# Layer 0's front: scores and router logits in one product, transposed values, row-tiled attention, four consecutive tokens per partition

### What does this kernel compute?

```python
# x (4, 512, 128), ctx_768 (4, 32, 96), all float32
x = x + xattn0(layernorm(x), ctx)      # one head, 32 keys: softmax((z Wq + bq)(ctx Wk + bk)^T / sqrt(128)) (ctx Wv + bv)
x = x + moe0(layernorm(x))             # logits = z Wg, top 2 of 8 experts, softmax of the two values times alpha;
                                       # each expert: layernorm again with its own weight and bias, 128 -> 512, gelu, 512 -> 128
x = x + xattn1(layernorm(x), ctx)      # 16 heads of 8, clip, softmax, NaN guard, Wo, bo
z = layernorm(x)
x = x + z + moe1(z)                    # router silu(z rw1 + rb1) rw2 + rb2, top 2 of 8 experts with silu
```

### What was edited?

The key map of each batch gets the eight columns of the centred router weights, so that one product of 40 columns gives scores and the tokens' part of the logits, which VectorE keeps and adds later; the products `logits_of_x` go. The values are made once, transposed, with their bias added by ScalarE at eviction, and are turned back by transposes; the products `values` of layer 0 and those of one bias row go. The weighted sum uses four products of 32 rows per batch, each into a bank of its own, in place of one with block-diagonal values. The second pair's inverse square roots move from GpSimd (where they stood between the scatters) to a square root on ScalarE and a reciprocal on VectorE; the function table of the experts is touched right after it. The gates are computed from a tanh in place of an exponential in both layers. A partition holds four consecutive tokens of a batch in place of tokens 128 apart, in the load of x, the loads of the experts' output and the store. The zero products are placed anew: 8 ahead of the probabilities, 2, 16 and 20 around the ranks, 45 ahead of the experts. Some column and DMA orders change with it.

```diff
-        x_dram = a["x"].rearrange("b (t p) d -> p (b t) d", p=P)
-        out_dram = out.rearrange("b (t p) d -> p (b t) d", p=P)
+        x_dram = a["x"].rearrange("b (p t) d -> p b t d", p=P)
...
-                    sp.dma_start(back[:, b, 0, :, :], src.rearrange("(t p) d -> p t d", p=P)).then_inc(sem(f"back_{b}"), 16)
+                    sp.dma_start(back[:, b, 0, :, :], src.rearrange("(p t) d -> p t d", p=P)).then_inc(sem(f"back_{b}"), 16)
...
-            power_a(1, 0, TP)
+            power_a(1, 0, TB)
+            power_a(2, TB, TP)
...
             power_r0(2, 1, 2)
-            scatter_rows(0, 0, 0, TB)
-            power_r0(3, 2, 4)
-            for b in range(1, BATCHES):
+            for b in range(BATCHES):
                 scatter_rows(0, b, 0, TB)
             scatter_ffn(0)
...
+                pe.wait_ge(sem("wg_ready"), 1)
                 for t in range(TB):
                     n = TB * b + t
-                    m = mm(bank[2 + b // 2][:, KEYS * (n % TP):KEYS * (n % TP + 1)], xT_all[:, n, :], key_map[:, KEYS * b:KEYS * (b + 1)], start=True, stop=True)
+                    m = mm(bank[2 + b // 2][:, KE * (n % TP):KE * (n % TP + 1)], xT_all[:, n, :], key_map[:, b, :], start=True, stop=True)
...
-                pe.wait_ge(sem("bk_loaded"), 16)
-                pe.wait_ge(sem("ones_ready"), 1)
                 pe.wait_ge(sem("ctxT_ready"), 1)
-                mm(bank[5][:, 0:P], wk[0][:, :], ctxT[:, :], start=True, stop=False)
-                mm(bank[5][:, 0:P], bias_row[0:1, 3, :], ones_f[0:1, :], start=False, stop=True).then_inc(sem("k_ready"), 1)
+                mm(bank[5][:, 0:P], wk[0][:, :], ctxT[:, :], start=True, stop=True).then_inc(sem("k_ready"), 1)
+                warm_up(2, bank[2])
+                pe.wait_ge(sem("wg_loaded"), 16)
+                mm(bank[6][:, 0:E], centre[:, :], wg[:, :], start=True, stop=True).then_inc(sem("wg_done"), 1)
                 turn_x0(0)
                 pe.wait_ge(sem("wqT_ready"), 1)
                 pe.wait_ge(sem("kT_ready"), 1)
...
                 pe.wait_ge(sem("bq_wide_ready"), 1)
                 mm(bank[5][:, P:2 * P], bq_wide[:, :], kT[:, 0, :], start=True, stop=True).then_inc(sem("key_bias_done"), 1)
                 turn_x0(1)
+                pe.wait_ge(sem("wv_loaded"), 16)
+                mm(bank[3][:, P:2 * P], wv[0][:, :], ctxT[:, :], start=True, stop=True).then_inc(sem("vT_done"), 1)
+                warm_up(2, bank[7])
                 scores0(0)
-                pe.wait_ge(sem("bv_loaded"), 16)
-                pe.wait_ge(sem("wv_loaded"), 16)
-                mm(bank[3][:, 2 * P:3 * P], wv[0][:, :], ctxT[:, :], start=True, stop=False)
-                mm(bank[3][:, 2 * P:3 * P], bias_row[0:1, 0, :], ones_f[0:1, :], start=False, stop=True)
-                pe.wait_ge(sem("wg_loaded"), 16)
-                mm(bank[3][:, 3 * P:3 * P + E], centre[:, :], wg[:, :], start=True, stop=True).then_inc(sem("values_done"), 1)
                 scores0(1)
-                pe.wait_ge(sem("ctxT_ready"), 2)
-                values(0, bank[7])
                 turn_x0(2)
                 pe.wait_ge(sem("vT_ready"), 1)
-                pe.wait_ge(sem("wg_ready"), 1)
+                pe.wait_ge(sem("key_bias_ready"), 1)
                 for b in range(BATCHES):
-                    m = mm(bank[5][:, 2 * P + E * b:2 * P + E * (b + 1)], vT_wide[:, b, :], wg_centred[:, :], start=True, stop=True)
-                m.then_inc(sem("vw_done"), 1)
+                    mm(bank[5][:, 2 * P + E * b:2 * P + E * (b + 1)], vT_wide[:, b, :], key_map[:, b, KEYS:], start=True, stop=True)
+                for b in range(BATCHES):
+                    m = nc.tensor.transpose(bank[7][:, D * b:D * (b + 1)], vT_wide[:, b, :], ident[:, :])
+                m.then_inc(sem("v_ready"), 1)
                 turn_x0(3)
                 pe.wait_ge(sem("small_loaded"), 16 * N_SMALL_DMAS)
-                pe.wait_ge(sem("xT_copied0"), 3)
-                nc.tensor.transpose(bank[0][:, 0:N_SMALL], small_rows[:, :], ident[0:N_SMALL, 0:N_SMALL]).then_inc(sem("cols_turned"), 1)
-            def logits_of_x(i):
-                got = bank[(6, 1)[i]]
-                mm(got[:, 0:TP * E], nothing[:, :], nothing[:, 0:TP * E], start=True, stop=False)
-                for n in range(TP):
-                    mm(got[:, E * n:E * (n + 1)], xT_all[:, TP * i + n, :], wg_centred[:, :], start=False, stop=False)
+                nc.tensor.transpose(bank[6][:, 0:N_SMALL], small_rows[:, :], ident[0:N_SMALL, 0:N_SMALL]).then_inc(sem("cols_turned"), 1)
+                scores0(2)
+                scores0(3)
+                pe.wait_ge(sem("v_sb_ready"), 1)
...
-                pe.wait_ge(sem("vw_wide_ready"), 1)
+                pe.wait_ge(sem("cols_ready"), 1)
...
-            def attend0(b):
-                pe.wait_ge(sem("v_wide_ready"), 1)
-                if b >= 2:
-                    pe.wait_ge(sem("attended0"), b - 1)
-                mm(bank[4 + b % 2][:, :], probsT[:, b, :], v_wide[:, b, :, :].rearrange("p t d -> p (t d)"), start=True, stop=True)\
-                    .then_inc(sem("att_done"), 1)
+            def attend0(i):
+                if i > 0:
+                    pe.wait_ge(sem("attended0"), i)
+                for b in groups(0)[i]:
+                    for t in range(TB):
+                        p = slice(KEYS * t, KEYS * (t + 1))
+                        m = mm(bank[ATTENDED0[t]][:, D * (b % 2):D * (b % 2 + 1)], probsT[p, b, :], v_sb[p, b, :], start=True, stop=True)
...
-            idle = bank[7]
-            for i, (b0, b1) in enumerate(groups(0)):
-                logits_of_x(i)
-                pe.wait_ge(sem("v_wide_ready"), 1)
-                warm_up(5, idle)
+            for i in range(PAIRS):
+                warm_up(8, bank[1 + i])
                 turn_probs0(i)
+                if i == 0:
+                    warm_up(2, bank[1])
                 logits_of_attention(i)
-                attend0(b0)
-                attend0(b1)
-                if i == 0:
-                    scores0(2)
-                    scores0(3)
-                warm_up(8, idle)
+                attend0(i)
+                warm_up((16, 20)[i], bank[2])
                 rank(0, i)
-            warm_up(16, idle)
+            warm_up(45, bank[2])
...
-            act.dma_start(bias_row[0:1, 3, :], vec(a["L0_xattn_bk"])).then_inc(sem("bk_loaded"), 16)
-            act.dma_start(x_sb[:, TB:2 * TB, :], x_dram[:, TB:2 * TB, :]).then_inc(sem("x_loaded_1"), 16)
-            act.dma_start(bq_col[:, :], a["L0_xattn_bq"].rearrange("(p o) -> p o", o=1)).then_inc(sem("bq_loaded"), 16)
-            act.dma_start(bias_row[0:1, 0, :], vec(a["L0_xattn_bv"])).then_inc(sem("bv_loaded"), 16)
+            for n, name in enumerate(["bk", "bq"]):
+                act.dma_start(bias_col[:, n:n + 1], a[f"L0_xattn_{name}"].rearrange("(p o) -> p o", o=1)).then_inc(sem(f"{name}_loaded"), 16)
             act.dma_start(wg[:, :], a["L0_ffn_Wg"]).then_inc(sem("wg_loaded"), 16)
-            act.dma_start(x_sb[:, 3 * TB:, :], x_dram[:, 3 * TB:, :]).then_inc(sem("x_loaded_3"), 16)
+            act.dma_start(x_sb[:, TB:2 * TB, :], x_dram[:, 1, :, :]).then_inc(sem("x_loaded_1"), 16)
+            act.dma_start(bias_col[:, 2:3], a["L0_xattn_bv"].rearrange("(p o) -> p o", o=1)).then_inc(sem("bv_loaded"), 16)
+            act.dma_start(x_sb[:, 3 * TB:, :], x_dram[:, 3, :, :]).then_inc(sem("x_loaded_3"), 16)
...
-            def spread_v_wide():
-                act.wait_ge(sem("v_cleared"), 1)
+            def widen_vT():
+                act.wait_ge(sem("bv_loaded"), 16)
+                act.wait_ge(sem("vT_done"), 1)
+                s.activation(vT_wide[:, :, :].rearrange("p b (g k) -> p b g k", g=GROUP),
+                             bank[3][:, P:2 * P].rearrange("p (b k) -> p b k", b=BATCHES).unsqueeze(2).broadcast_to([P, BATCHES, GROUP, KEYS]),
+                             ACT.Identity, bias=bias_col[:, 2:3]).then_inc(sem("vT_ready"), 1)
+            def copy_v():
                 act.wait_ge(sem("v_ready"), 1)
+                act.wait_ge(sem("vw_cleared"), 1)
                 for r in range(GROUP):
                     p = slice(KEYS * r, KEYS * (r + 1))
-                    m = s.copy(v_wide[p, :, r, :], bank[7][p, :].rearrange("p (b d) -> p b d", b=BATCHES))
-                m.then_inc(sem("v_wide_ready"), 1)
-            def spread_vw_wide():
-                act.wait_ge(sem("vw_done"), 1)
-                for r in range(GROUP):
-                    p = slice(KEYS * r, KEYS * (r + 1))
-                    m = s.copy(vw_wide[p, :, r, :], bank[5][p, 2 * P:2 * P + BATCHES * E].rearrange("p (b e) -> p b e", b=BATCHES))
-                m.then_inc(sem("vw_wide_ready"), 1)
+                    s.copy(vw_wide[p, :, r, :], bank[5][p, 2 * P:2 * P + BATCHES * E].rearrange("p (b e) -> p b e", b=BATCHES))
+                s.copy(v_sb[:, :, :].rearrange("p b d -> p (b d)"), bank[7][:, :]).then_inc(sem("v_sb_ready"), 1)
...
```

(155 more changed lines are left out.)

51 lines of the change are left out of this document (20 added, 31 removed).

### Where does the old version spend its time?

The page is one execution under the profiler, slowest core; times in us unless marked ns, Lnnn a source line. Parts: engine busy times, 40 slices in busy tenths (PEclk is TensorE's granted clock), DMA queues, the critical chain, the costliest instruction groups (busy, mean ns, idle before and its releaser), DMA issues.

```text
span 370.4 us, 7610 instructions
## 1 busy us (share of the span) xinstructions
PE 304.7 (82%) x2031; PEld 244.5 (66%) x2031; DVE 254.8 (69%) x832; ACT 177.6 (48%) x393; POOL 177.1 (48%) x190
## 2 busy tenths in 40 slices
PE   7998777299999999677888999985649999999900
PEld 4775522299999999423556666542339999999900
DVE  4326768577777776166988676888866777777635
ACT  3040502367776776302557671465525666666500
POOL 4223377777765555761100000347777765555520
PEclk9557566589999999879899999999868999999975
DMA  5990011344233201499000000001144333320148
GB/s 157 309 234 2 15 44 45 80 107 119 88 104 94 65 28 36 118 348 270 2 0 3 0 3 0 0 25 44 59 103 110 104 87 100 79 53 22 39 105 236
DMA packets 39353, 31.82 MB, mean 86 GB/s; under 512 B 5528, under 2 KB 33144, under 8 KB 39312
## 3 DMA queue, kind: packets, MB, share of 16 engines
q1 hardware_dynamic: 29052, 20.10, 20.7%
q0 software_dynamic: 4544, 8.54, 6.9%
q10 hardware_dynamic: 5716, 2.69, 2.8%
HBM read 20.52 MB, written 11.70 MB: 87 GB/s over the span
## 4 chain that ended last, share of the span: by engine, by line
PE 61%; DVE 17%; DMA 6%; POOL 5%; issue 5%; ACT 3%; SPq 1%; ACTq 0%; DVEq 0%; POOLq 0%
PE bank L650 20%; PE bank L662 18%; POOL sent L432 4%; DMA back<-contrib 3%; PE bank L690 3%; PE bank L707 3%; PE bank L473 2%; PE bank L640 2%; PE bank L681 2%; ACT nan_junk L952 1%; PE bank L760 1%; DVE sc L1367 1%; PE bank L757 1%; PE bank L485 1%; DMA x_sb<-in_x 1%
## 5 line engine op out<-in xcount | busy, mean ns | idle before, releaser
L420 POOL DMA_INDIRECT contrib<-y_out,xs x78 | 80.8, 1036 | 51.2 <-ACT y_out L929 42.4
L650 PE MATMUL bank<-xT,staged 128*128 128x128 f32 x624 | 86.0, 283 | 2.2 <-DVE staged L1297 2.2
L662 PE MATMUL bank<-w,hid 128*128 x624 | 83.7, 278 | 1.3 <-ACT hid L924 1.3
L650 PEld LDWEIGHTS bank<-xT,staged 128*128 128x128 f32 x624 | 79.3, 199 | 2.6 <-issue 2.6
L662 PEld LDWEIGHTS bank<-w,hid 128*128 128x128 f32 x624 | 76.8, 194 | 1.7 <-issue 1.6
L1307 DVE TENSOR_TENSOR hid<-bank,staged 128x512 f32<-128x512 f32 x78 | 53.9, 692 | 34.8 <-PE bank L650 34.1
L432 POOL DMA_INDIRECT sent<-row,slot x64 | 62.7, 980 | 31.1 <-issue 17.8
L924 ACT ACTIVATE hid<-hid 128x512 f32<-128x512 f32 x78 | 49.2, 630 | 38.9 <-DVE hid L1307 33.7
L473 PE MATMUL bank<-nothing 128*128 128x512 bf16 x139 | 44.5, 464 | 4.6 <-POOL back L439 3.5
L1297 DVE COPY staged<-table 128x646 f32 (+1 forms) x78 | 41.3, 529 | 8.8 <-issue 4.5
L929 ACT ACTIVATE y_out<-y_raw,xs 128x128 f32<-128x128 f32 x78 | 31.3, 401 | 17.1 <-DVE y_raw L1317 11.0
(11 more groups left out here) (232 smaller groups left out, 420.7 us busy)
## 6 DMA issues: line engine op xcount, KB each, us to landing
xs<-sent SPq DMA_DIRECT2D x78, 66.0 KB, 2.0
table<-in_L_ffn_fc_w SPq DMA_DIRECT2D x1, 2048.0 KB, 8.7
back<-contrib SPq DMA_DIRECT2D x8, 256.0 KB, 5.5
back<-contrib ACTq DMA_DIRECT2D x8, 256.0 KB, 6.4
table<-in_L_ffn_we SPq DMA_DIRECT2D x1, 2048.0 KB, 12.7
contrib<-y_out,xs POOLq DMA_INDIRECT x78
sent<-pad_tile SPq DMA_DIRECT2D x18, 66.0 KB
sent<-row,slot POOLq DMA_INDIRECT x64, 2.3
```

Of the source, the lines that this page charges most:

```text
L420: pool.indirect_dma_start(out=contrib[l], out_offset=bass.IndirectOffsetOnAxis(ap=xs[:, j, AT_DEST:AT_DEST + 1].bitcast(I32), axis=0), in_ ...
L650: m = mm(bank[2 + h][:, P * f:P * (f + 1)], staged[:, j % STAGED, P * f:P * (f + 1)], xT[:, h, :], start=True, stop=True)
L662: m = mm(bank[4 + h][:, 0:D], hid[:, h, P * f:P * (f + 1)], w2[:, one(e), f, :].rearrange("p o d -> p (o d)"), start=(f == 0), stop=(f == ...
```

### How fast was the old version?

| | |
|---|---|
| time, median of 3 | 372.44 us |
| profiled execution | 372.18 us, span 370.4 us |
| busy: PE, DVE, ACT, POOL | 304.7 (82%), 254.8 (69%), 177.6 (48%), 177.1 (48%) us |
| chain that ended last | PE 61%, DVE 17%, DMA 6%, POOL 5%, issue 5%, ACT 3% |
| granted TensorE clock, 15 to 30 us / 38 to 50 / 50 to 72 / 72 to 146 | 0.50 / 0.52 / 0.66 / 0.97 |
| DVE busy in 50 to 72 us | 18.42 of 22 us |
| POOL busy in 50 to 72 us | 16.37 of 22 us |

### What was expected?

Taken to bound: the first 72 us, where every step waits for the one before, then VectorE binding. 372.4 - 6.3 (4.5 front, 1.5 loads and store, 0.3 table loads) = 366.1 us; 8 times in 10 between 362.6 and 369.6.

### Did it help?

New time over old: 0.9558, so faster.

The kernel before took 371.36 us (median of 4, 370.25 to 373.35), the changed one 354.29 us (median of 4, 353.8 to 358.5): ratio 0.9558, 95% interval 0.9506 to 0.9609, 17.1 us less. Its profiled execution took 353.8 us, span 352.0 us against 370.4. Executions of one kernel differ by several microseconds here, and so does their granted clock; medians are of all executions, ratios leave the disturbed ones out, and a moment read from a trace is that of its one profiled execution.

The account below looks back on a forecast made before the run.

Parts of the forecast that it names:

- the first term: Front, up to the experts' first second-half product: 4.5 us gained together.
- I estimate 2 us for the first pair: TensorE before the first attention: removed logits and value products, less zero products, transposes and a wait, gain 2 us.
- As much for the second pair: Second pair in the front: another 2 us gained, so the scatters start earlier.
- The 4 us of the scatters: Sixteen indirect scatters before the experts: with the inverse square roots off their queue they end about 4 us earlier.
- VectorE then binds: After the scatters: VectorE stages the first weights at 68.5 instead of 70.6 us, first product 3.1 us earlier.
- The 1.4 us that zero products up to the experts were to give the experts' first products: Experts' start: zero products up to there and a function table loaded before gain 1.4 us by the first second-half product.
- The forecast's way to a slower kernel: Ahead of the experts: clock stays low, 45 zero products take 19 us, about 374.5 us; slower by over 1%: 0.04.
- "1.5 us" for the two loads of the experts' output and the store: Loads of the experts' output, twice on the path, and the store: pieces grow fourfold, 1.5 us gained for all three.
- 0.3 us for table loads in layer 1's router: Layer 1's router: saved function table loads gain 0.3 us.
- stay as they are: The experts' 39 tiles and layer 1's attention: no change in time.

Follow-up runs that it names:

- TensorE's part alone: Kernel before without the tokens' logits, layer 0's value products and one-row bias products, plus two early pairs of zero products: 362.1 us, ratio 0.9719.

### Why was the prediction wrong, step by step?

The forecast was 6.3 us less (366.1 us, range 362.6 to 369.6); measured were 17.1. The direction was right, the size of the first term was not.

**The main cause** is that TensorE lost products from a stretch that it bounded at half clock, so that the first attention was added 12.0 us earlier, at 18.8 us instead of 30.8. In the kernel before TensorE ran at 1.2 GHz from 8 us to about 31 us. From the first scores to the first attention that kernel took 17.0 us, TensorE all but always busy; after the change that stretch is 8.0 us (10.8 to 18.8), at 2.4 GHz. The removed products held 7.4 us of the old stretch: 4.0 for the values with their one-row bias product, 3.4 for the tokens' logits. With these and the other bias products of one row left out of the kernel before and four zero products put in early, nothing else changed, the first attention was added at 20.6 us and the time was 362.1 us against 371.8. The clock still fell at 12 us in that kernel, so these 10.2 us don't need a clock that stays full: they are about the old lengths of the products, 7.4 us, and the 2.5 us that the four early zero products were worth alone. The other way round, with the removed products put back into the changed kernel, the clock fell at 12 us and the attention was added at 30.4 us in the profiled execution.

**"I estimate 2 us for the first pair" was the step that failed:** what TensorE would gain before the first attention. It was 12.0. The products to be removed were listed at their right length, 3.56 and about 4 us, but most of it was then given back for new zero products, transposes and a wait, at half clock, the clock of the old rows. In the changed kernel they ran at full clock: eight zero products took 1.90 us, the transposes of the values 0.63. The forecast also had no term for the first scores, which at 2.4 GHz were ready 3.0 us earlier. The clock was treated as a property of the stretch and not as something that the change could move.

**"As much for the second pair"** passed the same lead on, at the wrong size: the second pair's attention came 12.75 us earlier, the 12.0 of the first and 0.75 of its own.

**The 4 us of the scatters came as foretold.** The inverse square roots between them had cost about 4 us; without them the sixteenth scatter started at 49.5 us instead of 65.5, 12.1 us of that by the earlier start and 3.9 by the gap that closed. The gap paid only 0.9 us, at the step from the staged weights to the first product (2.03 us before, 1.11 after), since VectorE then binds, as was forecast: its first weights were staged 13.2 us earlier, the lead that it got from the first attention and 1.2 us more.

**The 1.4 us that zero products up to the experts were to give the experts' first products** didn't come: from the first product to the first second-half product took 3.59 us before and 3.60 after. The 45 zero products took 11.56 us and ended at 55.7 us; the first product started at 58.5 and ran at half clock again, 1.69 us:

```profile
44.18 11.56 PE L471 MATMUL bank<-nothing 128*128 128x512 bf16 x45
...
58.52 1.69 PE L644 MATMUL bank<-xT,staged 128*128 128x128 f32 x8 [2.27 <-ACT xT L909]
```

The windows of the changed kernel between them (stretch, its us, busy us of PE, PEld, DVE, ACT, POOL with counts, granted clock, DMA share, GB/s):

```profile
52.00:56.00 4.00, 3.94 (x20) 1.71 (x18) 3.52 (x19) 0.00 (x0) 2.92 (x4) 1.00 0.31 87
56.00:58.00 2.00, 0.24 (x1) 0.05 (x1) 0.94 (x4) 0.00 (x0) 1.70 (x2) 1.00 0.58 133
58.00:62.00 4.00, 3.48 (x18) 3.48 (x19) 1.69 (x3) 1.95 (x4) 3.09 (x4) 0.62 0.45 105
```

TensorE was all but idle from 56 to 58 us, and after that pause the clock was granted in part only (0.62 from 58 to 62 us). The forecast's way to a slower kernel, 45 zero products at half clock in front of the experts, didn't come either: they were done 2.8 us before the first product could start. Its 19 us were high as well: 16 such products in 6.37 us make 17.9 us for 45.

**"1.5 us" for the two loads of the experts' output and the store was right in kind and too small.** Four consecutive tokens per partition made 2 KB pieces. At the end it was worth 2.3 us: from the landing of the last rows to the end 11.85 us against 14.15, and 13.95 with the old token order put back alone into the changed kernel. Between the layers the traces before and after show nothing, 3.60 and 3.65 us for the first load, but with the old order put back alone it took 4.77, so up to 1.1 us may lie there. The Trainium skill, DMA: Bandwidth & Descriptors, "Why small descriptors are slow (HBM only)", names a fixed cost of each packet; the traces agree in kind, 39,353 packets before, 30,422 after and 39,637 with the old order back, for the same 31.8 MB.

**"0.3 us for table loads in layer 1's router"** was nothing: ScalarE's table loads went from 12 to 5, yet from the first of the router's to the first rows of the experts the lead went from 14.6 to 14.7 us. They stood beside VectorE's work. The Trainium skill, ScalarE: Activation LUTs, "Table sets: the hidden batching unit", says that functions are loaded in sets, tanh together with exp in one and with sigmoid in another; the trace agrees in that the gates by tanh no longer cause a load between the silus.

**Layer 1's experts "stay as they are"** missed by 1.4 us: the lead grew from 14.7 to 16.1 us there. 0.6 us of it was there when their first weights were staged. The other 0.8 came from the first second-half products, which took 1.10 us against 1.91, at full and at half clock; why the clock was back sooner wasn't tried.

**What the rest of the change added** is read from traces and not tried by itself, but for the token order. The kernel before with TensorE's part alone kept its lead, 10.2 us at the first attention, 10.3 at the first weights and 9.5 at the end. The changed kernel had 12.0, 13.2 and 18.4 us there.

**What stays open** is what makes the clock fall in the front. It isn't the early zero products (without them the changed kernel kept it), not the one-row products alone (left out of the kernel before, it still fell; one put into the changed kernel, it held), not the other removed products alone (put back into the changed kernel, it held, with the attention at 21.5 us) and not the busy time (with as much in zero products it held, 21.8 us). All removed products together dropped it in the profiled execution, and the two shortest executions of that kernel, 364.3 and 369.2 us, were about 5.5 us or more over the four shortest with the one-row product left off (356.8 to 358.8 us). Each kernel has one trace, so a clock that falls in some executions of a kernel and not in others isn't ruled out.

### What carries over to other kernels?

Before costing removed or added TensorE work from old rows, read the granted clock of that stretch: at half clock a product on the critical path is worth twice what it would be at full clock, and if the clock stays high after the change, all that stays gets shorter too. State the forecast for both levels and give the two cases their chances. Follow one early lead through the kernel: here the later stages passed on the 12.0 us of the first attention and added 6.4 to it by the end.

### What did the runs show of the hardware?

A TensorE that is busy all the time can be granted half its clock for long: 6.00 of 6 and 8.00 of 8 us busy from 8 to 22 us, with a granted clock of 0.50. And a small addition may cost many times its length: with one product of 1.1 us on top of 2.7 us that did no such harm, the first attention came 8.9 us later. That is one profiled execution of each, and the shortest times of the two kernels, 364.3 and 356.8 us, point the same way. Products of 32 rows are cheap: the eight of a pair took 0.70 us at full clock, where the block-diagonal form took 3.42 us for the same pair at half clock, and 1.96 us at full clock (in the kernel before with the four early zero products).
